# Half the places for gathered rows, and a first layer in chunks, in a recommendation tower

### What is the reference?

```python
e = jnp.stack([tbl_0[ids[:, 0]], ..., tbl_31[ids[:, 31]]], axis=1)   # (512, 32, 256)
iu, ju = jnp.triu_indices(32, k=1)
z = jnp.einsum('bnd,bmd->bnm', e, e)[:, iu, ju]                      # 496 dot products a sample
h = jnp.concatenate([z, dense_ctx], axis=1)                          # + 16 context features
h = jnp.maximum(h @ W_top1 + b_top1, 0.0)                            # 512 -> 512
h = jnp.maximum(h @ W_top2 + b_top2, 0.0)                            # 512 -> 256
y = h @ W_top3                                                       # 256 -> 1
```

### Which lines change?

It does three things. The places of `rows` go from 16 to 8 (`RING`), so tile n shares its place with tile n - 8. The batches are four of 128 samples instead of 256, 128 and 128; of the first three, each pair of tiles from `TURN` on is followed by one chunk of the first layer with its context features, for four pairs, then by the second layer and the third a pair later each. PSUM places are laid out for 128 columns, so each chunk starts its own sum. And VectorE adds the row numbers of the first four tiles in an instruction of their own, ahead of the others.

```diff
-RING = 16
+RING = 8
...
-N = 256
+N = 128
...
-BATCHES = [(0, 64), (64, 32), (96, 32)]
+BATCHES = [(0, 32), (32, 32), (64, 32), (96, 32)]
...
-        mlp_ps = [psum(f"mlp_ps{i}", [P, 2, N]) for i in range(2)]
+        mlp_ps = [psum(f"mlp_ps{i}", [P, 4, N]) for i in range(2)]
...
-            pool.wait_ge(numbered, 1)
             for n in range(TILES):
+                if n in (0, FIRST):
+                    pool.wait_ge(numbered, 1 if n == 0 else 2)
                 if n >= RING and n % 2 == 0:
...
-            nc.vector.tensor_tensor(row_number[:], ids_sb[:, 0:B // J],
-                                    ids_sb[:, B // J:B // J + 1].broadcast_to([P, B // J]), ALU.add).then_inc(numbered, 1)
+            for tiles in (slice(0, FIRST), slice(FIRST, TILES)):
+                some = ids_sb[:, tiles]
+                nc.vector.tensor_tensor(row_number[:, tiles], some, ids_sb[:, TILES:TILES + 1].broadcast_to(some.shape),
+                                        ALU.add).then_inc(numbered, 1)
...
-                    if p == TURN[batch] + 1:
+                    if p == TURN[batch] + KH1:
                         for n in range(KH2):
                             relu2(batch, n)
-                    if p == TURN[batch] + 2:
+                    if p == TURN[batch] + KH1 + 1:
                         keep_y(batch)
...
-                    if p == TURN[batch]:
-                        relu1(batch)
+                    if TURN[batch] <= p < TURN[batch] + KH1:
+                        relu1(batch, p - TURN[batch])
...
-                    if p == TURN[batch]:
-                        context(batch)
-                        z_complete(batch)
-                        for n in range(KH1):
-                            if n >= 2:
-
-                                pe.wait_ge(h1_ready, batch * KH1 + (n - 1))
-                            layer1(batch, n)
-                    if p == TURN[batch] + 1:
+                    n = p - TURN[batch]
+                    if 0 <= n < KH1:
+                        if n == 0:
+                            z_complete(batch)
+                        if n >= 2:
+
+                            pe.wait_ge(h1_ready, batch * KH1 + (n - 1))
+                        context(batch, n)
+                        layer1(batch, n)
+                    if n == KH1:
 
                         pe.wait_ge(h1_ready, batch * KH1 + KH1)
-                        for n in range(KH2):
-                            layer2(batch, n, range(KH1))
-                    if p == TURN[batch] + 2:
+                        for i in range(KH2):
+                            layer2(batch, i, range(KH1))
+                    if n == KH1 + 1:
                         layer3(batch)
```

More of the change, by code:

```diff
@@ L29 @@
 MM = S // Q
-N = 256
+N = 128
 WARM = 14
-BATCHES = [(0, 64), (64, 32), (96, 32)]
+FIRST = 4
+BATCHES = [(0, 32), (32, 32), (64, 32), (96, 32)]
 LAST = len(BATCHES) - 1
@@ L150, in product_ps @@
             if n >= 2 * LAST_PAIR:
-                return mlp_ps[0][:, 0, P * (n % 2):P * (n % 2 + 1)]
+                return mlp_ps[0][:, n % 2, :]
             return gram_ps[n // UNIT % 2][:, n % UNIT].rearrange("p j f -> p (j f)")
         def h2_ps(batch, n):
-            return mlp_ps[n][:, 0, 0:count(batch)]
+            return mlp_ps[n][:, 2, 0:count(batch)]
         def y_ps(batch):
-            return mlp_ps[0][0:1, 1, 0:count(batch)]
+            return mlp_ps[0][0:1, 3, 0:count(batch)]
         block = stack.enter_context(nc.Block())
@@ L283, in _, with relu1 @@
         def _(act):
-            def relu1(batch):
+            def relu1(batch, n):
                 act.wait_ge(b1_loaded, 16)
-                for n in range(KH1):
-                    act.wait_ge(h1_done, batch * KH1 + (n + 1))
-                    nc.scalar.activation(h1_sb[:, n, 0:count(batch)], h1_ps(batch, n), ACT.Relu,
-                                         bias=b1_sb[:, n:n + 1]).then_inc(h1_ready, 1)
+                act.wait_ge(h1_done, batch * KH1 + (n + 1))
+                nc.scalar.activation(h1_sb[:, n, 0:count(batch)], h1_ps(batch, n), ACT.Relu,
+                                     bias=b1_sb[:, n:n + 1]).then_inc(h1_ready, 1)
             def unit(u):
@@ L306, in _ @@
             spread(act, nc.scalar.copy, LAST_CELLS[1], z_act, LAST_UNIT)
-            relu1(LAST)
+            for n in range(KH1):
+                relu1(LAST, n)
         @block.tensor
@@ L353, in last_gram, with context @@
                 product(TILES - 1).then_inc(gram_ready, 1)
-            def context(batch):
+            def context(batch, n):
                 pe.wait_ge(ctx_loaded, 32)
[L357 to L362, removed]
+                if batch and n == 0:
                     pe.wait_ge(y_ready, batch)
[L365 to L368, removed]
+                nc.tensor.matmul(h1_ps(batch, n), w1c_sb[:, n * P:(n + 1) * P], ctx_sb[:, samples(batch)],
+                                 start=True, stop=False)
             def z_complete(batch):
@@ L380, in layer1 @@
                     done = nc.tensor.matmul(h1_ps(batch, n), w1z_sb[:, m, n * P:(n + 1) * P], z[:, m, samples(batch)],
-                                            start=False, stop=(m == MM - 1), skip_group_check=True)
+                                            start=False, stop=(m == MM - 1))
                 done.then_inc(h1_done, 1)
@@ L424, in _ @@
             last_gram()
-            context(LAST)
+            pe.wait_ge(last_xt_ready[0], 1)
+            pe.wait_ge(last_xt_ready[1], 1)
+            pe.wait_ge(blocks_ready, 2 * LAST_UNIT)
+            for n in range(KH1):
+                context(LAST, n)
             for _ in range(WARM):
-                nc.tensor.transpose(mlp_ps[1][:, 1, 0:P], identity[:], identity[:])
+                nc.tensor.transpose(mlp_ps[1][:, 3, :], identity[:], identity[:])
             z_complete(LAST)
```

3 lines of the change are left out of this document (1 added, 2 removed).

### What did one profiled run look like?

The page is one execution under the profiler, slowest core; times in us unless marked ns, Lnnn a source line. Parts: engine busy times, 40 slices in busy tenths (PEclk is TensorE's granted clock), DMA queues, the critical chain, the costliest instruction groups (busy, mean ns, idle before and its releaser), DMA issues.

```text
span 229.7 us, 2734 instructions
## 1 busy us (share of the span) xinstructions
PE 151.3 (66%) x962; PEld 136.9 (60%) x962; DVE 75.2 (33%) x236; ACT 63.7 (28%) x190; POOL 122.6 (53%) x135
## 2 busy tenths in 40 slices
PE   0659005586648663956378999584755997669695
PEld 0448004586647563956276898473745996669594
DVE  0110003543516261526161007370617008264531
ACT  2101001433514151325141123250506035153441
POOL 3777763675757575757575034575757526510010
PEclk9999655579957995699887699979799589988999
DMA  1593331322323232333232102323232303210000
GB/s 46 136 365 110 98 114 46 93 80 81 113 71 109 79 103 79 96 88 94 83 99 77 37 26 62 98 90 96 83 101 75 108 9 96 82 49 0 0 0 3
DMA packets 7759, 18.80 MB, mean 82 GB/s; under 512 B 2593, under 2 KB 3489, under 8 KB 7618
## 3 DMA queue, kind: packets, MB, share of 16 engines
q0 software_dynamic: 6144, 16.79, 24.9%
q1 hardware_dynamic: 1602, 1.84, 2.6%
HBM read 18.62 MB, written 0.00 MB: 81 GB/s over the span
## 4 chain that ended last, share of the span: by engine, by line
PE 46%; another core or an unknown queue 19%; issue 10%; DVE 10%; ACT 8%; DMA 3%; POOL 2%; DVEq 0%; ACTq 0%
PE gram_ps L335 24%; PE xt_ps L314 7%; PE mlp_ps L380 7%; ACT z L187 5%; DVE slots L228 4%; PE mlp_ps L388 3%; DVE z L187 3%; ACT xt L209 3%; DMA rows<-in_table,row_number 2%; POOL rows L197 2%; PE mlp_ps L367 2%; DVE xt L209 2%; DVE slots L238 1%; DMA ids_sb<-in_ids 1%
## 5 line engine op out<-in xcount | busy, mean ns | idle before, releaser
L197 POOL DMA_INDIRECT rows<-in_table,row_number x128 | 121.7, 951 | 79.7 <-PE xt_ps L314 31.8
L335 PE MATMUL gram_ps<-xt 128*128 128x128 f32 x504 | 84.1, 320 | 65.0 <-DVE xt L209 23.9
L335 PEld LDWEIGHTS gram_ps<-xt 128*128 128x128 f32 x504 | 75.9, 230 | 71.9 <-issue 26.1
L209 DVE COPY xt<-xt_ps 128x512 f32<-128x512 f32 x32 | 22.1, 691 | 99.7 <-remote 47.9
L314 PE MATMUL xt_ps<-identity,rows 128*128 128x128 f32 x256 | 47.6, 315 | 10.5 <-DMA rows<-in_table,row_number 10.5
L314 PEld LDWEIGHTS xt_ps<-identity,rows 128*128 128x128 f32 x256 | 36.0, 164 | 13.0 <-issue 6.9
L209 ACT COPY xt<-xt_ps 128x512 f32<-128x512 f32 x31 | 18.2, 586 | 65.1 <-remote 34.5
L187 DVE COPY z<-slots 32x32 f32<-32x32 f32 x142 | 30.8, 217 | 2.3
L187 ACT COPY z<-slots 32x32 f32<-32x32 f32 x111 | 27.1, 244 | 9.6 <-DVE slots L238 6.9
L228 ACT COPY slots<-gram_ps 32x256 f32<-32x256 f32 (+1 forms) x32 | 11.6, 361 | 61.4 <-PE gram_ps L335 47.7
L228 DVE COPY slots<-gram_ps 32x256 f32<-32x256 f32 (+1 forms) x32 | 13.1, 410 | 11.3 <-PE gram_ps L335 8.0
(11 more groups left out here) (26 smaller groups left out, 22.5 us busy)
## 6 DMA issues: line engine op xcount, KB each, us to landing
rows<-in_table,row_number POOLq DMA_INDIRECT x128
w1z_sb<-in_w1z SPq DMA_DIRECT2D x1, 1024.0 KB
w_sb<-in_w SPq DMA_DIRECT2D x1, 512.0 KB
ids_sb<-in_ids SPq DMA_DIRECT2D x1, 64.5 KB, 1.9
identity<-in_eye SPq DMA_DIRECT2D x1, 64.0 KB, 2.1
upper_sb<-in_takes_upper SPq DMA_DIRECT2D x1, 64.0 KB
ctx_sb<-in_ctx_t SPq DMA_DIRECT2D x1, 32.0 KB
w1c_sb<-in_w1c SPq DMA_DIRECT2D x1, 32.0 KB
```

The lines of the kernel that those rows point to most:

```text
L197: nc.gpsimd.indirect_dma_start(rows[:, n % RING, :], None, table, bass.IndirectOffsetOnAxis(ap=row_number[:, n:n + 1], axis=0),).then_inc( ...
L209: copy(xt[:, p % XT_RING], xt_ps[p % 2][:]).then_inc(xt_ready[p % 2], 1)
L335: done = nc.tensor.matmul(product_ps(n), x, x, start=(k == 0), stop=(k == KD - 1))
```

### How long did it take before?

| | us |
|---|---|
| median of 3 runs (lowest, highest) | 233.93 (232.72, 234.01) |
| the profiled execution | 231.57 |
| its span, first to last instruction | 229.7 |
| TensorE busy in the span | 151.3 (66%) |
| GpSimd busy in the span | 122.6 (53%) |
| mean granted clock of TensorE | 0.843 |

### Did it help?

Run time went down by 7.7%.

The changed kernel takes **212.01 us** (median of four runs, 211.44 to 213.45), the kernel before 233.97 beside it: a ratio of 0.923, 95% interval 0.911 to 0.936. Ratios here are taken over the faster runs of each kernel alone, so this one is not the quotient of the two medians, 0.906. Forecast were 217 us and a range of 208 to 228. The profiled execution took 212.17 us, of which 210.4 are the span; before it was 231.57 and 229.7.

A forecast was written before the change was run, and what follows sets the result against it. GpSimd's gathers set the clock, their back-to-back issue holding up TensorE's signals until it pauses; 231.57 - 10.0 + 3.5 - 14.0 + 3.9 - 0.1 = 214.9, plus 2.4 for the median gives 217 us, range 208 to 228.

The forecast's parts named there:

- eight places, start: At the start GpSimd stops after tile 16, not 24, its pause freeing pair 4's signal earlier: -10.0 us.
- eight places, end: At the end the gathers last four pairs longer, at the regular pace: +3.5 us.
- old middle batches: Between tiles 77 and 127, the two middle batches' cost over the regular pace vanishes: -14.0 us.
- three batches in chunks: Three batches of 128, chunks partly uncovered by TensorE's idle time and shorter gather runs: 1.3 us each, +3.9 us.
- first four tiles: At the start GpSimd waits less for the numbering, an add of 4 columns first: -0.1 us.
- from the profiled execution to the median: Whole run: the runs' median lay 2.4 us above the profiled execution before, so +2.4 us was added.
- second rival: The start's stall has another cause, so eight places give nothing back there: 227 us, chance 0.12.
- central reading: While gathers are issued back to back, TensorE's signals get through for about two pairs, then not before GpSimd pauses.
- third rival: In the batches the chunks do not hide in TensorE's idle time, 6.3 us a batch: 232 us, chance 0.08.
- six near a batch: Sign: GpSimd's pauses come after about eight tiles in the middle, but after six near a batch.
- The other signs: VectorE's longest wait near 8 us, middle pauses 1.9, no GpSimd wait over 3, last gather some 22 before the end.
- nil margin of the middle: Pair 22's rows there 4.5 us after pair 18's release, transposes at 4.4: just fits with eight places, booked 0.

The follow-up runs named there:

- one_number: Changed kernel with the numbering of all 128 tiles in one instruction again; 213.71 us, ratio 0.920 to the kernel before.
- late_weights: Kernel before, sixteen places, with the loads of the big weights held back until TensorE has signalled 12 pairs; 233.17 us, ratio 1.013.
- own_pause: Kernel before, sixteen places, with GpSimd waiting ahead of its 17th gather for the rows of its own 16th; 232.21 us, ratio 0.986.

### Why was the prediction right, and where its sizes were off?

The sign, the sizes of the two largest terms and the place of the mechanism held; the time is 5 us below the forecast, inside its range. Two misses make up nearly all of these 5 us, 2.2 in the chunks and 2.6 in the step to the median, both the same way. Term by term, on the profiled executions:

| term | forecast | measured | from |
|---|---|---|---|
| eight places, start | -10.0 | -9.9 | 17th gather at 25.57, 25th at 35.63, less the first gather's 0.2 |
| ramp after the first pause | not booked | -0.8 | 20 tiles 1.5 us over the regular pace before, 22 tiles 0.7 over it after |
| eight places, end | +3.5 | +3.9 | 30.1 - 22.4 = 7.7 saved behind the 127th gather, and 8 x 1.455 = 11.6 more to it |
| old middle batches | -14.0 | -14.0 | as in the prediction |
| three batches in chunks | +3.9 | +1.7 | 39th gather at 58.28, 127th at 187.99: 129.7 us, 88 x 1.455 = 128.0 |
| first four tiles | -0.1 | -0.2 | first gather 3.04, before 3.25; 0.13 of it by one_number |
| from the profiled execution to the median | +2.4 | -0.2 | 212.17 and 212.01 |

- **The start** was right to a tenth: GpSimd stops after tile 16, and all follows from there. The second rival, another cause, is closed as far as the loads go by late_weights, and at large by the copy of pair 4, which comes with the first pause in the seven kernels with eight places and no added wait (25.34 to 25.82).
- **The central reading** was right in kind and too strict in form. Signals are late while gathers follow each other by 1.25 us for four tiles or more, and prompt with gaps of 0.8 us once a pair, or of 0.45 us or more at most gathers; but one can get through in a run (late_weights), and it may still trail a pause (own_pause). That about two pairs get through is not a count of signals.
- **The mis-sized term** is the chunks' cost, 1.3 a batch, which measured 0.5 to 0.6. The prediction had 0.8 of it from shorter runs, with the full pause behind each run of three pairs, and up to 1.6 from chunks that TensorE's idle time does not cover. Both were too high. From the first batch on, the pause shrinks with the run: 1.8 to 2.0 us behind eight tiles, 1.6 behind six, 1.2 to 1.4 behind four and 0.63 to 1.03 behind two, so a pair takes 2.8 to 3.2 us in all of them, near the regular 2.91. And nothing stands out: in the batches the granted clock was 0.96 to 1.00. The prediction named the clock only as an argument against its third rival, beside rows that did not show it (in the earlier trace rows the busier cycle has the lower clock), and did not book it. The sign "six near a batch" was too narrow in the same place: the runs are of two, four and six tiles.
- **The step to the median** was the other half of the miss. The profiled execution of before (231.57) was faster than each of the runs it is compared with (232.72 to 234.47), that of after (212.17) lay at its median; the 2.4 us belonged to the one execution, not to the kernel. Nothing in the mechanism bears on this term.
- **The other signs** held: longest wait of VectorE 9.4 (about 8 forecast), pauses of 1.8 to 2.0 us after eight tiles in the middle, no wait of a gather over 3 us (2.6), the last gather at 189.24, 21.2 us before the end (about 22). TensorE waits 10.5 us for rows before and after, so the nil margin of the middle cost nothing.
- The rule of the Trainium skill in "SBUF — State Buffer", section "Who interferes with whom", that PE and ACT never wait on anyone, is about ports. The runs don't contradict it: they show TensorE's signals late, and nothing that says a port is the reason. By it the prediction put 227 as the time; 212 was measured.

**Open:** on which path the signals are held up, and whether it is the gap in time or the smaller number of gathers in flight that lets them pass, since a wait for a landing changes both. The ends of matrix products are modelled in the profile, so it cannot tell either whether the signal or the transpose itself is late. A longer piece of GpSimd's own work between gathers would tell gap from number in flight; it wasn't tried.

### What carries over to other kernels?

When a copy waits long for a matmul that the timeline shows as done, look at what GpSimd issues in that time: a ring of places that lets it run far ahead can cost more than it hides, and half as many places took 6.4 us off the span here (ratio 0.972, interval 0.955 to 0.988). Split a long block of TensorE work into pieces that fit the idle time of each step: the two blocks cost 14.0 us here, the three batches of pieces 1.7. The granted clock was higher with the pieces too (0.96 to 1.00 against 0.77 and 0.67); how much of the gain is the clock's was not separated. And curing a wait is worth only what the cure leaves: the two kernels with prompt signals were slower than the one with late ones, because a pair of gathers with its gaps took 3.0 us instead of 2.91, and because the gaps held up the start.

### What was not expected of the hardware?

Signals of TensorE come up to 14 us late by the records (before the change) while indirect gathers follow each other by 1.25 us, and, with one exception in 65, within half a microsecond when each gather waits for the landing of the tile two before it. With that spacing the granted clock of TensorE also rose, to 0.984 over the span against 0.870, and the time was still longer (221.09 against 212.01).
